# The rows of negated maxima are put into the query ring by SyncE instead of GpSimd, in a new order of work

## The chip, the core and the metric

The kernel runs on one core of a Trainium2 chip. The core has TensorE for matmuls, VectorE, ScalarE and GpSimd for everything element by element, SyncE, which only issues transfers here, and 16 transfer engines that all queues share. The metric is the device time of one execution in microseconds; the time of a kernel is the median of its runs.

## What is computed

Four transformer layers (L0 to L3) in float32 on an input of 2 batches x 1024 tokens x 256 features, each with self-attention, cross attention to 77 context tokens, and an MLP with 1024 hidden units. There are 16 heads of 16 features. L2's self-attention is in windows of 128 tokens, shifted by 64, and its cross attention keeps the 16 largest scores of each row. Cut to what matters:

```python
def _attn(q, k, v, mask):                      # L0; L1 and L3 alike, without a mask
    s = jnp.einsum('bqhd,bkhd->bhqk', q, k) * scale
    s = jnp.where(mask, s, jnp.finfo(s.dtype).min)
    a = jax.nn.softmax(s, axis=-1)
    return jnp.einsum('bhqk,bkhd->bqhd', a, v)
...
q, k, v = (qkv[:, :, :, 0], qkv[:, :, :, 1], qkv[:, :, :, 2])      # L2, windows of 128
scores = jnp.einsum('bnqhd,bnkhd->bnhqk', q, k) / jnp.sqrt(jnp.float32(D))
...
top_s, top_i = jax.lax.top_k(scores, TOPK)                         # L2, cross attention
attn = jax.nn.softmax(top_s, axis=-1)
...
x = x + gate[:, None] * attn_out                                   # then cross attention, then
h = jax.nn.gelu(x_norm2 @ W_mlp1 + b_mlp1)                         # the MLP (L2: silu(a) * b)
x = x + gate_m[:, None] * (h @ W_mlp2 + b_mlp2)
```

## The kernel before

**Attention, twice scored.** Queries and keys are split into three bfloat16 parts each, which fill 96 partitions (`PARTS`) of a slot of `q_ring` (5 slots) and `k_ring` (3 slots). The work goes in groups: 2 heads x 1024 tokens in self-attention (8 groups a batch and layer), 4 heads x 512 tokens in cross attention (4 groups for each half of a batch). For a group, TensorE first computes the scores with queries on the partitions (step `first`: L1385 in full attention, L1389 in windows, L1395 in cross attention), and VectorE takes the maximum of each row (`row_max`, L1745 to L1751). TensorE transposes the 16 x 128 maxima (step `max`, L1410), and ScalarE negates them (`neg_max`, L1564). GpSimd splits them into three bfloat16 parts (step `max_split`, L1868 to L1871). Then the step `max_put` copies each part, 16 x 128 values or 4 KB, into one partition of the group's slot of `q_ring`, beside the queries (L1876, three transfers; in L0's cross attention a fourth, of a mask row, L1878). `k_ring` has ones there, so that the second scores, with keys on the partitions (step `score`: L1417 in cross attention, L1422 in windows, L1429 in full attention, with L1428 for the mask), come out of the matmul with the maximum taken off. They wait for the semaphore of the slot, `max_in`. ScalarE takes their exponential (`probs`, L1570), TensorE multiplies by the values (step `pv`: L1456, L1459, L1462), ScalarE copies the result to `out_stage` (L1582, L1585), and SyncE writes it to device memory (step `put`, L1218). In L2's cross attention the top-k steps (L1405, then L1762 to L1781 on VectorE, and L1436 on TensorE) take the place of the first and second scores.

**What sets the order.** The program of each engine is a fixed list that a planner makes on the host. Each batch and layer is a set of threads; a thread asks for its next step with `do(kind, [(engine, us), ...], after=..., lat=...)`, where the microseconds and the latency are the planner's own costs. The planner repeatedly takes the engine with the earliest step that can begin, and on it, among the steps that can begin within `REACH[engine]` of that, the one of the lowest rank; `rank_of` adds a number by kind and layer (`RANK`) and, for the second batch, `LATER[l] + SECOND[kind]`. `DELAY` is the earliest time of a batch's layer norms. Each engine runs its list strictly in order; waits on semaphores stand in front of instructions. So an instruction that waits holds up everything behind it on its engine, and SyncE's list (loads of the rings, writes of split queries and keys, of `out_stage`, and the sums and reciprocals of the softmax) is one queue.

**Fillers.** Where the planner expects TensorE to sit idle, it writes matmuls of the identity into a free slot of PSUM (L1289, L1293), one for each `FILL_ONE` = 0.11 us of 70 to 80% of the gap:

```python
gap = at - self.free["PE"]
if gap < 0.4:
    return
...
s["fill_o"], ... = int((gap - 0.15) * 0.8 / FILL_ONE), ...
```

PSUM is used in three rings: `ring_a` (2 slots, emptied by VectorE), `ring_b` (3 slots, emptied by ScalarE) and `ring_c` (sums of full attention).

## Time and profile before

| | |
|---|---|
| median of 3 runs | 2908.04 us (2906.60, 2908.04, 2916.17) |
| the profiled execution | 2916.84 us, its span 2915.0 us |
| TensorE | busy 2728.5 us (94%), 15136 matmuls |
| VectorE / ScalarE | busy 1893.7 us (65%) / 1425.8 us (49%) |
| GpSimd | busy 590.3 us (20%) |
| transfers | 286.78 MB, 98 GB/s on average |
| mean granted clock of TensorE | 0.976 of full speed |

The rows below come from one profiled execution. A span begins at the first instruction. In a group, the last number is the time the engine sat idle just before those instructions. "SPq" and "POOLq" are the issuing of transfers by SyncE and GpSimd; "to landing" is from the issue to the semaphore. An engine's waits name what ended them.

### The profile page before, as it was taken

What the parts mean: (1) busy time and instruction counts of PE and PEld (TensorE: products, weight loads), DVE (VectorE), ACT (ScalarE), POOL (GpSimd) and SP (SyncE); (2) the same over time, 40 slices, a digit from 0 to 9 for tenths busy, and PEclk for the clock granted to TensorE, in tenths of its full rate; (3) what the DMA queues carried; (4) which work ended last, traced back from release to release, by engine and by line L of the source; (5) the groups of instructions that cost most, each with busy time, mean ns of one, the idle gap of its engine ahead of it and who ended that gap; (6) DMA issues with size and microseconds to landing.
All of it is one profiled execution on the core that took longest, in us unless ns stands there. A gap on an engine that the chain in (4) does not pass through costs nothing. (4 is left out here: it accounts for less than half of the span.)

```text
span 2915.0 us, 47676 instructions
## 1 busy us (share of the span) xinstructions
PE 2728.5 (94%) x15136; PEld 1351.8 (46%) x15136; DVE 1893.7 (65%) x4209; ACT 1425.8 (49%) x2579; POOL 590.3 (20%) x999
## 2 busy tenths in 40 slices
PE   8999999999989999999988888898999999999899
PEld 5444344335544424334455566656645323224456
DVE  5977388642574783866344889668974884885621
ACT  3455635574445583566644444333221674785441
POOL 2110001131331110331125323411020010112510
PEclk9999999999999999999998999999999999999899
DMA  6333122433452312233066516521420322123621
GB/s 207 69 104 107 41 72 71 112 89 98 144 172 53 114 51 67 91 115 95 22 186 186 167 50 195 146 85 60 147 60 1 116 60 52 45 61 108 183 92 38
DMA packets 268153, 286.78 MB, mean 98 GB/s; under 512 B 70665, under 2 KB 207243, under 8 KB 267275
## 3 DMA queue, kind: packets, MB, share of 16 engines
q1 hardware_dynamic: 256651, 282.28, 33.0%
q0 software_dynamic: 11264, 1.46, 0.3%
q8 instruction: 133, 2.18, 0.3%
q14 instruction: 105, 0.86, 0.1%
HBM read 167.43 MB, written 114.72 MB: 97 GB/s over the span
## 5 line engine op out<-in xcount | busy, mean ns | idle before, releaser
L1570 ACT ACTIVATE probs<-ring_b 128x512 f32<-128x512 f32 (+1 forms) x1728 | 921.8, 599 | 457.9 <-PE ring_b L1429 359.9
L1748 DVE TENSOR_REDUCE row_max<-ring_a 128x1 f32<-128x1024 f32 x512 | 602.0, 1218 | 151.7 <-PE ring_a L1385 150.9
L1429 PE MATMUL ring_b<-q_ring,k_ring 100*128 100x512 bf16 x1536 | 526.8, 381 | 10.5 <-ACT probs L1570 2.8
L1385 PE MATMUL ring_a<-k_ring,q_ring 96*128 96x512 bf16 x1536 | 450.1, 383 | 27.9 <-DVE row_max L1748 16.1
L1462 PE MATMUL ring_c<-probs,v_and_ones 128*17 128x512 f32 x3072 | 402.0, 599 | 1.8 <-ACT probs L1570 1.2
L1745 DVE CUSTOM_DVE_ANT_0 w_mlp<-ring_a,w_mlp 128x1024 bf16<-128x1024 f32 x256 | 302.1, 1222 | 49.6 <-PE ring_a L1385 48.4
L1868 POOL CAST neg_max_parts<-neg_max 16x128 bf16<-16x128 f32 x112 | 37.6, 336 | 1392.1 <-ACT neg_max L1564 1141.3
L1429 PEld LDWEIGHTS ring_b<-q_ring,k_ring 100*128 100x128 bf16 x1536 | 145.7, 97 | 349.9 <-issue 241.5
L1385 PEld LDWEIGHTS ring_a<-k_ring,q_ring 96*128 96x128 bf16 x1536 | 135.5, 98 | 250.5 <-issue 153.6
L1485 PE MATMUL ring_b<-h_feat,w_mlp 128*128 128x512 f32 x512 | 230.3, 595 | 1.4 <-ACT h_feat L1541 0.8
L1497 PE MATMUL ring_a<-w_mlp 128*128 128x256 f32 x1024 | 226.1, 380 | 5.0 <-DVE w_mlp L1803 2.4
L1799 DVE TENSOR_TENSOR x_tok<-x_tok,ring_a 128x512 f32<-128x512 f32 x96 | 65.6, 684 | 242.7 <-PE ring_a L1497 153.0
L1588 ACT ACTIVATE w_mlp<-ring_b,bias_cols 128x512 f32<-128x512 f32 x128 | 87.8, 688 | 249.1 <-PE ring_b L1485 248.6
L1497 PEld LDWEIGHTS ring_a<-w_mlp 128*128 128x128 f32 x1024 | 193.0, 190 | 35.6 <-issue 9.6
L1428 PE MATMUL ring_b<-w_mlp 128*128 128x512 bf16 x512 | 194.8, 381 | 1.1 <-DMA q_ring<-neg_max_parts 0.6
L1751 DVE TENSOR_REDUCE row_max<-ring_a 128x8 f32<-128x616 f32 (+1 forms) x128 | 111.4, 900 | 103.1 <-PE ring_a L1395 82.2
L1876 POOL DMA_DIRECT2D q_ring<-neg_max_parts x336 | 167.3, 502 | 39.1 <-POOL neg_max_parts L1871 29.8
L1554 ACT ACTIVATE raw<-ring_b,bias_cols 128x512 f32<-128x512 f32 (+1 forms) x104 | 69.0, 664 | 179.3 <-PE ring_b L1342 175.8
L1485 PEld LDWEIGHTS ring_b<-h_feat,w_mlp 128*128 128x128 f32 x512 | 95.4, 190 | 118.4 <-issue 109.4
L1697 DVE TENSOR_TENSOR raw<-raw,split 128x512 f32<-128x512 f32 (+1 forms) x104 | 69.9, 672 | 105.8 <-ACT split L1558 104.2
L1289 PE MATMUL ring_b<-ident_f 128*128 128x256 bf16 x939 | 131.7, 281 | 0.0
L1342 PE MATMUL ring_b<-h_feat,w_qkv 128*128 128x512 f32 x256 | 126.2, 622 | 1.5 <-issue 1.0
(143 smaller groups left out, 3346.4 us busy)
## 6 DMA issues: line engine op xcount, KB each, us to landing
q_ring<-scr_q SPq DMA_DIRECT2D x128, 384.0 KB, 4.3
scr_q<-split SPq DMA_DIRECT2D x64, 384.0 KB, 2.6
k_ring<-scr_k SPq DMA_DIRECT2D x64, 384.0 KB, 5.0
scr_q<-split SPq DMA_DIRECT2D x64, 256.0 KB, 3.0
scr_out<-out_stage SPq DMA_DIRECT2D x128, 128.0 KB, 2.5
scr_out<-out_stage SPq DMA_DIRECT2D x64, 256.0 KB, 2.4
h_feat<-scr_out SPq DMA_DIRECT2D x56, 256.0 KB
reciprocals<-scr_recip SPq DMA_DIRECT2D x56, 256.0 KB
```

What stands on the lines that cost most here:

```text
L1289: mm(ps[:, 0:2 * P], IDF[:].bitcast(bf16)[:, 0:P], IDF[:].bitcast(bf16), start=True, stop=True)
L1342: last = mm(ps[:, 0:s.width], w[:, k, at + s.hh * P:at + (s.hh + 1) * P], src[:, k, 0:s.width], start=k == 0, stop=k == KF - 1)
L1385: last = mm(ps[:, half * BLOCK:(half + 1) * BLOCK], q[0:PARTS, h, t * P:(t + 1) * P], k_view(g)[0:PARTS, h, half * BLOCK:(half + 1) * BLOC ...
L1428: mm(ps[:, :], IDB[:], MASKT[:, s.kt, q0:q0 + BLOCK], start=True, stop=False)
L1429: last = mm(ps[:, :], k_view(g)[0:ROWS, h, s.kt * P:(s.kt + 1) * P], q[0:ROWS, h, q0:q0 + BLOCK], start=not g.masked, stop=True)
L1462: last = mm(rows, VA[:, u.kt, g.heads[tile % 2], :], probs, start=u.kt == 0, stop=u.last)
L1485: last = mm(ps[:, 0:BLOCK], w1[:, k, at:at + P], HT[:, k, s.b, s.blk * BLOCK:(s.blk + 1) * BLOCK], start=k == 0, stop=k == KF - 1)
L1497: last = mm(ps[:, t * FEAT:(t + 1) * FEAT], HID[:, k, tok:tok + P], W2[:, k, :], start=k == 0, stop=k == HIDDEN // P - 1)
L1570: f(PT[0:n, s.pt, :], ps[0:n, :], ACT.Exp, **kw).then_inc(b_evac, 1)
L1745: v.tensor_tensor_reduce(out=JUNK[:, k, :], in0=ps, in1=MASKQ[:, t, :], scale=1.0, scalar=-3.4e38, op0=ALU.add, op1=ALU.max, accum_out=NM[ ...
L1748: v.tensor_reduce(NM[:, s.nm, s.u:s.u + 1], ps, AX.X, ALU.max).then_inc(a_evac, 1)
L1876: pool.dma_start(QR[PARTS + 1 + j:PARTS + 2 + j, g.q, :], MS[:, s.ms, j, :]).then_inc(max_in[g.q], 16)
```

## The change

`max_put` moves from GpSimd's list to SyncE's. SyncE waits for the split (`max_split`) and issues the same three or four transfers. The planner's costs of the step are 1.05 us (1.4 us with the mask row) on SyncE instead of 1.67 (2.15) on GpSimd, and a latency of 1.8 us (cross attention 2.2) instead of 1.9 (2.6). The tables that set the order are other ones throughout.

```diff
 RANK = dict(
-    init=(9.3, 10.7, 9.3, 11.3),
+    init=(15.9, 9.8, 3.8, 5.8),
...
-REACH = dict(PE=0.0, ACT=0.0, DVE=0.05, POOL=0.0, SP=0.2)
-DELAY = (7.5, 100)
...
-LATER = (-7, -6.5, -5, -40)
+REACH = dict(PE=0.0, ACT=0.05, DVE=0.05, POOL=1.2, SP=0.0)
+DELAY = (7.5, 7.5)
...
+LATER = (-29, -24.5, -35, -35)
...
-        s = yield do("max_put", [("POOL", 2.15 if g.edge else 1.67)], after=[d], lat=2.6 if g.cross else 1.9, g=g, ms=ms, of=d)
+        s = yield do("max_put", [("SP", 1.4 if g.edge else 1.05)], after=[d], lat=2.2 if g.cross else 1.8, g=g, ms=ms, of=d)
...
+                elif s.kind == "max_put":
+                    g = s.g
+                    sp.wait_ge(max_split, s.of.msplit_n + 1)
+                    for j in range(3):
+                        sp.dma_start(QR[PARTS + 1 + j:PARTS + 2 + j, g.q, :], MS[:, s.ms, j, :]).then_inc(max_in[g.q], 16)
+                    if g.edge:
+                        sp.dma_start(QR[PARTS:PARTS + 1, g.q, :], KR[PARTS:PARTS + 1, 0, :]).then_inc(max_in[g.q], 16)
...
-                elif s.kind == "max_put":
-                    g = s.g
-                    for j in range(3):
-                        pool.dma_start(QR[PARTS + 1 + j:PARTS + 2 + j, g.q, :], MS[:, s.ms, j, :]).then_inc(max_in[g.q], 16)
-                    if g.edge:
-                        pool.dma_start(QR[PARTS:PARTS + 1, g.q, :], KR[PARTS:PARTS + 1, 0, :]).then_inc(max_in[g.q], 16)
```

In the changed file, lines of TensorE, ScalarE, VectorE and GpSimd stand 7 further down (before `max_put` on GpSimd), and the put is at L1213.

GpSimd's list, in L1's cross attention of the second batch, first half of its tokens (four groups, two shown), before:

```order
L1868 CAST neg_max_parts<-neg_max 16x128
L1869 TENSOR_TENSOR neg_max<-neg_max,neg_max_parts 16x128
L1870 CAST neg_max_parts<-neg_max 16x128
L1871 TENSOR_TENSOR neg_max_parts<-neg_max,neg_max_parts 16x128
L1876 DMA q_ring<-neg_max_parts 1x16x128 x3
L1868 CAST neg_max_parts<-neg_max 16x128
```

and now:

```order
L1875 CAST neg_max_parts<-neg_max 16x128
L1876 TENSOR_TENSOR neg_max<-neg_max,neg_max_parts 16x128
L1877 CAST neg_max_parts<-neg_max 16x128
L1878 TENSOR_TENSOR neg_max_parts<-neg_max,neg_max_parts 16x128
L1875 CAST neg_max_parts<-neg_max 16x128
```

The three transfers are gone from between two splits. SyncE's list at the same place now (`scr_q` to `q_ring` is a load of the ring, `out_stage` to `scr_out` an output, `scr_recip` to `reciprocals` the broadcast reciprocals of a softmax):

```order
L1202 DMA q_ring<-scr_q 96x4x512
L1225 DMA scr_out<-out_stage 64x512 x2
L1257 DMA reciprocals<-scr_recip 128x1x64
L1257 DMA reciprocals<-scr_recip 128x1x448
L1213 DMA q_ring<-neg_max_parts 1x16x128 x3
L1225 DMA scr_out<-out_stage 64x512 x2
L1213 DMA q_ring<-neg_max_parts 1x16x128 x3
L1202 DMA q_ring<-scr_q 96x4x512
L1213 DMA q_ring<-neg_max_parts 1x16x128 x3
L1225 DMA scr_out<-out_stage 64x512 x2
L1213 DMA q_ring<-neg_max_parts 1x16x128 x3
```

The puts now stand between loads of the ring and outputs. Of the 112 puts, 33 stand right behind an output, 15 right behind a load and 12 right behind another put; right behind a put stands a load 31 times, an output 23 times and another put 12 times.

TensorE's list, early in L2's cross attention of the first batch (`topk_scores`, with `w_mlp` the MLP of the second batch, which runs beside it), before:

```order
L1405 MATMUL ring_a<-ctx_keys,q_ring 128x77 x8
L1497 MATMUL ring_a<-w_mlp 128x256 x16
L1436 MATMUL ring_b<-ident_f,topk_scores 77x128 x8
L1474 MATMUL ring_a<-w_out,h_feat 128x256 x4
L1289 MATMUL ring_b<-ident_f 128x256 x6
L1405 MATMUL ring_a<-ctx_keys,q_ring 128x77 x8
L1293 MATMUL ring_b<-ident_f 128x256 x39
L1436 MATMUL ring_b<-ident_f,topk_scores 77x128 x8
L1293 MATMUL ring_a<-ident_f 128x256 x4
L1405 MATMUL ring_a<-ctx_keys,q_ring 128x77 x8
```

and now:

```order
L1412 MATMUL ring_a<-ctx_keys,q_ring 128x77 x8
L1492 MATMUL ring_b<-h_feat,w_mlp 128x512 x14
L1443 MATMUL ring_b<-ident_f,topk_scores 77x128 x4
L1296 MATMUL ring_a<-ident_f 128x256 x3
L1443 MATMUL ring_b<-ident_f,topk_scores 77x128 x4
L1504 MATMUL ring_a<-w_mlp 128x256 x16
L1412 MATMUL ring_a<-ctx_keys,q_ring 128x77 x8
```

Between the scores of these groups stand 3 fillers (L1296) instead of 49 (L1289, L1293), and 30 matmuls of the MLP instead of 16. Counted over the whole listing, TensorE has 1705 fillers now (848 at L1296 and 486 at L1300 into ring b, 136 and 235 into ring a) where it had 1760, and otherwise the same matmuls. The fillers before the top-k scores (L1405) fall from 181 to 93, those before the first scores of full attention (L1385) rise from 374 to 498. ScalarE loads an activation table 33 times instead of 35.

## Rows read from the trace of the kernel before

**Rows 1.** The page: busy time of each engine; TensorE's clock in 40 slices, in tenths.
```profile
PE 2728.5 (94%) x15136; PEld 1351.8 (46%) x15136; DVE 1893.7 (65%) x4209; ACT 1425.8 (49%) x2579; POOL 590.3 (20%) x999
...
PEclk9999999999999999999998999999999999999899
```

**Rows 2.** Groups by line: fillers; shapes, count, busy us, mean ns, idle before.
```profile
L1289 PE MATMUL ring_b<-ident_f 128*128 128x256 bf16 x939 | 131.7, 281 | 0.0
...
L1293 PE MATMUL ring_b<-ident_f 128*128 128x256 bf16 x514 | 66.0, 279 | 0.1
...
L1293 PE MATMUL ring_a<-ident_f 128*128 128x256 bf16 x205 | 28.7, 285 | 0.0
...
L1289 PE MATMUL ring_a<-ident_f 128*128 128x256 bf16 x102 | 19.0, 281 | 0.0
```

**Rows 3.** Waits of TensorE: what it waited for, total us, times, longest.
```profile
PE ring_b L1422 <- DMA q_ring<-neg_max_parts: 18.3, 7, 3.6
...
PE ring_b L1417 <- DMA q_ring<-neg_max_parts: 11.5, 8, 3.4
...
PE ring_a L1395 <- DMA q_ring<-scr_q: 5.2, 3, 2.4
...
PE ring_a L1405 <- DMA q_ring<-scr_q: 4.9, 2, 3.0
...
PE ring_b L1422 <- ACT probs L1570: 2.9, 3, 2.4
...
PE ring_a L1395 <- DMA q_ring<-k_ring: 2.9, 1, 2.9
```

**Rows 4.** The same, of 1457 to 1603 us, then of 2690 to 2790 us.
```profile
PE ring_b L1422 <- DMA q_ring<-neg_max_parts: 11.8, 4, 3.6
...
PE ring_b L1417 <- DMA q_ring<-neg_max_parts: 8.2, 4, 3.4
```

**Rows 5.** Timeline of GpSimd in cross attention: start, us, what, idle before.
```profile
1565.60 0.28 POOL L1868 CAST neg_max_parts<-neg_max 16x128 bf16<-16x128 f32 x1
...
1567.52 1.48 POOL L1876 DMA_DIRECT2D q_ring<-neg_max_parts  x3 [0.29 <-POOL neg_max_parts L1871]
1569.00 0.28 POOL L1868 CAST neg_max_parts<-neg_max 16x128 bf16<-16x128 f32 x1
```

**Rows 6.** Three slices: stretch, length, busy us and counts, clock, transfer share, GB/s.
```profile
1530.40:1603.20 72.80, 61.61 (x522) 36.65 (x519) 32.15 (x55) 35.59 (x74) 38.08 (x77) 0.86 0.62 186
2040.50:2113.40 72.90, 65.98 (x437) 46.29 (x436) 71.42 (x322) 15.23 (x25) 6.12 (x5) 0.91 0.47 147
2696.40:2769.20 72.80, 59.22 (x401) 32.99 (x399) 48.70 (x98) 32.12 (x63) 37.86 (x76) 0.89 0.62 183
```

**Rows 7.** GpSimd's issues: group by line; transfers with KB each, us to landing.
```profile
L1876 POOL DMA_DIRECT2D q_ring<-neg_max_parts x336 | 167.3, 502 | 39.1 <-POOL neg_max_parts L1871 29.8 <-issue 7.9 <-POOL x_tok L1860 0.6
...
q_ring<-neg_max_parts POOLq DMA_DIRECT2D x336, 4.0 KB, 2.0
...
q_ring<-k_ring POOLq DMA_DIRECT2D x16, 4.0 KB, 2.3
```

**Rows 8.** SyncE's issues: ns least, median, most; then us to landing.
```profile
L1202 SPq DMA_DIRECT2D q_ring<-scr_q x128: 304/330/2499, 63.0 to 2763.2; - x128
...
L1205 SPq DMA_DIRECT2D q_ring<-k_ring x16: 502/572/597, 493.5 to 856.4; - x16
...
scr_out<-out_stage SPq DMA_DIRECT2D x128, 128.0 KB, 2.5
...
q_ring<-k_ring SPq DMA_DIRECT2D x16, 4.0 KB, 4.0
```

**Rows 9.** Timeline of SyncE's queue: three issues of a split.
```profile
1557.47 2.12 SPq L1175 DMA_DIRECT2D scr_q<-split  x3
```

**Rows 10.** Waits of SyncE's queue, the longest in total.
```profile
SPq L1175 <- DVE split L1699: 562.1, 83, 119.3
```

**Rows 11.** Transfer queues: packets, MB, share of the 16 transfer engines.
```profile
q0 software_dynamic: 11264, 1.46, 0.3%
```

More of the change, by code:

```diff
@@ L283 @@
 RANK = dict(
-    init=(9.3, 10.7, 9.3, 11.3),
-    mod=(2.1, -3, 3.8, 5.8),
-    prep=(4.6, -12, -4, 4.6),
-    out=(-3, -12, -12, -12),
-    ctx=(3.1, 20, 5.1, 7.1),
-    load=(20, -1.2, 0.8, -3.2),
-    cross_f=(11.3, 6.1, 5.7, 3.1),
-    cross_s=(6.3, -1.1, -4.2, 1.0),
-    mlp=(9.0, 8.0, 4.0, -1.4),
-    self_f=(-12, 18.8, -12, 11.8),
-    self_pv=(15, 24, 7.1, 24),
-    self_s=(-9.8, 8.2, -5.8, 8.2),
-    tk=(10.1, 0.1, -12, 9.9),
-    tk_s=(-0.5, 6.1, -9.2, -5.2),
-    win_f=(-6, -12, -4, 0),
-    win_s=(10.5, 8.5, 7.5, 6.5),
-)
-REACH = dict(PE=0.0, ACT=0.0, DVE=0.05, POOL=0.0, SP=0.2)
-DELAY = (7.5, 100)
-SECOND = dict(init=-15, mod=-9, prep=-4, out=4, ctx=-24, load=-14, cross_f=7,
-              cross_s=13, mlp=-3, self_f=-3, self_pv=24, self_s=-8, tk=-5, tk_s=-20,
-              win_f=-19, win_s=4)
-LATER = (-7, -6.5, -5, -40)
+    init=(15.9, 9.8, 3.8, 5.8),
+    mod=(-3.7, -3.7, 1.5, 17.7),
+    prep=(11.6, -11, -9, 5.9),
+    out=(3.0, -0.7, 3, -6.7),
+    ctx=(10.0, 3.0, 10.0, 6.2),
+    load=(-2.2, -2.2, 4.8, 2.8),
+    cross_f=(2.1, 3.1, 4.1, 0.1),
+    cross_s=(7.8, 10.8, 12.8, 0.8),
+    mlp=(7.9, 6.7, 6.9, -0.1),
+    self_f=(-4.0, 23, 1.8, 4.4),
+    self_pv=(18, 19, -4.8, 19),
+    self_s=(-7.8, 15, 22, 3.2),
+    tk=(13.2, -3, -8, 11.2),
+    tk_s=(-8, 6.9, -4.3, -12),
+    win_f=(5.5, 11.9, -6, 5.5),
+    win_s=(0.8, 10.5, -2.2, 10.5),
+)
+REACH = dict(PE=0.0, ACT=0.05, DVE=0.05, POOL=1.2, SP=0.0)
+DELAY = (7.5, 7.5)
+SECOND = dict(init=12, mod=24, prep=6, out=9, ctx=-24, load=-17, cross_f=0,
+              cross_s=17, mlp=-14, self_f=15, self_pv=24, self_s=-22, tk=13, tk_s=-6,
+              win_f=9, win_s=24)
+LATER = (-29, -24.5, -35, -35)
 FILL_ONE = 0.11
```

## The prediction

> **What bounds the kernel now.** The page's busy shares come first: TensorE is busy for 2728.5 of 2915.0 us, VectorE for 65% and ScalarE for 49% [rows 1]. TensorE sets the pace, and the time is its useful work, which the change leaves alone, plus its filler matmuls, plus its idle time, 2915.0 - 2728.5 = 186.5 us. The fillers come second, in the groups by line: 939 + 514 + 205 + 102 = 1760 matmuls on the identity, busy for 131.7 + 66.0 + 28.7 + 19.0 = 245.4 us, 0.139 us each of pipelined busy time [rows 2] (the 281 ns of one run into the next). A filler stands where the planner expects a gap; it is idle time with another name. So only 245.4 + 186.5 = 432 us can move at all. Third, TensorE's waits: on the rows of negated maxima it waits 18.3 + 11.5 = 29.8 us in 15 waits, before the second scores of the window stage (L1422) and of cross attention (L1417) [rows 3]; eight of them, 11.8 us in four and 8.2 us in four, lie in two short stretches [rows 4]. That is all of the idle time that belongs to the moved transfers. GpSimd as a whole is busy for 20% of the span [rows 1], but in cross attention its work comes in bursts: from 1565.60 to 1569.00 us it does nothing but split and put, one group in 3.40 us, of which the puts are 1.48 us and a gap before them 0.29 us [rows 5]. Last, the slices: where these waits are thick, TensorE's granted clock is low, 0.86 at 1530 to 1603 us and 0.89 at 2696 to 2769 us [rows 6]; elsewhere it is mostly at its upper level, 2.4 GHz (nine tenths or more in nearly all slices) [rows 1].
>
> **Fillers.** The listing of the changed kernel has 848 + 486 + 235 + 136 = 1705 fillers, 55 fewer. 55 x 0.139 us = -7.7 us. Top-k cross attention gives the largest piece: there matmuls of the other batch's MLP now stand where fillers stood. This term assumes that a gap which the planner no longer expects is gone; it is instructions counted and priced by their row. Bounds: -7.7 us, and 0 if each comes back as idle time.
>
> **The path of one put.** Before, from the last split instruction to the landing, a group takes 0.29 us, three issues of 0.49 us (1.48 us), and a median of 2.0 us to land [rows 5, 7]. For an issue by SyncE the nearest rows are 0.33 us, the median of a load of the ring, and 0.57 us, the median of the one transfer of the same 4 KB into the same tile that SyncE issues already (L1205) [rows 8]; three issues of a split in a busy stretch took 2.12 us [rows 9]. Three issues cost 1.0, 1.7 or 2.1 us. The path is then shorter by 0.29 + 1.48 - 1.0 = 0.77 us, or longer by 2.12 - 1.77 = 0.35 us. I take 0.4 us shorter, between the quiet price and that of L1205, the transfer most like it. Over 15 waits this is -6.0 us, but something else is late next: the score also waits for ring b, which ScalarE empties (2.9 us before L1422 are such waits already) [rows 3]. I book half, -3.0 us, with ends of -12 and +5.
>
> **What GpSimd gets back.** It loses 352 issues (336 of the parts, 16 of the edge row), 167.3 us for the parts [rows 7]. Almost all lie beside TensorE's work and cost nothing. In a burst the next group's split starts 1.48 us earlier, so its period falls from 3.40 to 1.9 us, and a group that is late by backlog is up to 1.5 us less late. Waits that are latency and not backlog gain nothing here. I take two late groups, one in each short stretch, -3 us; ends 0 and -12 (eight waits).
>
> **What SyncE has to carry.** SyncE gets 352 issues, by the prices above 116 to 200 us, and each of the 112 puts first waits for its split. Queued behind it are the loads of q_ring, the writes of out_stage and of split, and the reciprocals; in the order the next step after a put is a load 31 times and an output 23 times. TensorE waited for loads of the ring that SyncE issues 5.2 + 4.9 + 2.9 = 13.0 us in 6 waits [rows 3]. If a put stood ahead of each, it would be 1.0 to 1.7 us later: +6 to +10 us. Much of what SyncE holds was waiting anyway (it sat 562.1 us on splits in 83 waits) [rows 10], so I take two of the six, +3 us; ends 0 and +10. That a put waits for something ahead of it in SyncE's queue belongs here too: 33 of 112 stand right behind an output that waits for ScalarE.
>
> **Landing.** I take no change, 2.0 us. The nearest rows disagree. GpSimd's 4 KB edge row lands in 2.3 us [rows 7]; SyncE's 4 KB row into the same tile takes 4.0 us, while SyncE's outputs of 128 KB land in 2.5 us [rows 8]. L1205 is always issued just after a 384 KB load, which only 15 of the 112 puts are, so I stay near the outputs. The ends are -0.5 and +2.0 us for a put, on 15 waits -8 and +30 us. The Trainium skill, "DMA: Bandwidth & Descriptors", section "Specifications", gives about 1 us to the first byte for a transfer from GpSimd and about 0.6 us for one from SyncE; by that, as an estimate, each put would land 0.4 us earlier and the sum would be 6 us lower. The two edge rows, 2.3 against 4.0 us, do not bear it out behind a large load.
>
> **At nothing.** Two table loads fewer on ScalarE (35 to 33 in the listing), which is half idle.
>
> **Sum.** -7.7 - 3.0 - 3 + 3 = -10.7 us on the profiled execution, 2916.84 us. That execution is 8.8 us above the median of the three runs (2908.04), though one of them took 2916.17; the difference is applied to the median: 2908.0 - 10.7 = 2897.3 us.
>
> **Rival 1, slower: the rows wait behind loads.** GpSimd's queue carries these 4 KB rows and nothing else, 352 transfers with 1.46 MB in the whole run [rows 11]. On SyncE's a row follows whatever was issued before it. If puts land like L1205, 1.7 us later than GpSimd's edge row, 15 waits grow by 26 us: 2897.3 + 25.5 = 2923 us. For it: 4.0 against 2.3 us for the same transfer; the low-clock stretches, where the waits are, move 183 to 186 GB/s with the transfer engines 62% busy [rows 6]. Against it: the 2.5 us of the outputs. It decides from a landing of 2.0 + 10.7 / 15 = 2.7 us, where the gain is gone, and is slower beyond the bound from 3.3 us. The Trainium skill, same page, section "Queues, rings and completion order", says that a transfer engine takes turns between the queues it has work for, packet by packet; by that rule a small transfer has a turn of its own on GpSimd's queue and loses it on SyncE's, which speaks against this change. The two medians agree with it in sign.
>
> **Rival 2, no change: the gaps move.** 186.5 - 29.8 = 157 us of idle time has nothing to do with the maxima. The order is new everywhere, and 7% more of that cancels the sum: 2908 us. For it: the fillers before L1385 rise (374 to 498) while those before the top-k scores fall (181 to 93), so gaps are moved as much as closed; VectorE is busy 71.42 of 72.9 us at 2040 to 2113 us [rows 6], and no order of TensorE helps there.
>
> **Rival 3, a larger gain.** The waits on the puts go by half, -15 us instead of -6, SyncE costs nothing, and the clock in their stretches rises: at 0.93 instead of 0.86 the 61.6 us of busy time in that slice are some 5 us less [rows 6]. -7.7 - 15 - 5 = -28 us, 2880 us.
>
> **Rival 4, the put is not earlier.** SyncE is held at an earlier instruction when the split is done, so that path and burst gain nothing and each second wait grows by 1 us (+7), on top of +3: 2908.0 - 7.7 + 10 = 2910 us; with the fillers coming back as idle time 2918 us.
>
> **Numbers.** A measurement of this kernel can tell about 0.3%, 8.7 us, from no change. Forecast 0.38 (own range 2888 to 2906), rival 2 0.27, rival 3 0.17, rival 1 0.12, rival 4 0.06. Faster by over 0.3%, below 2899.3 us: 0.28 of the forecast's 0.38 and rival 3, 0.45. Slower by over 0.3%, above 2916.8 us: rival 1, half of rival 4 and 0.03 of rival 2, 0.18. Within: 0.37. The range for 8 in 10 is 2874 to 2926 us: it takes in rivals 1 and 3, the -8 us end of the landing and the +10 us end of SyncE together with it.
>
> **What would show it.** In the profile after: 1705 fillers at 0.14 us; TensorE's waits on the rows of the maxima a few us below 29.8; landing of the 336 transfers near 2.0 us; their issues by SyncE 0.33 to 0.57 us each; TensorE's waits on loads of the ring 13 to 19 us; GpSimd's splits in cross attention under 3.40 us apart; a clock above 0.86 in that slice. A landing above 2.7 us makes the sum wrong through rival 1; waits on the maxima as before with idle time near 194 us mean rival 2.

## The result and the profile after

The changed kernel takes 2961.44 us (median of 4 runs, 2945.42 to 2965.27), the kernel before beside it 2911.37 us (median of 4, 2906.6 to 2916.17). The ratio is 1.0161 with a 95% interval of 1.0119 to 1.0204: slower by 50 us, where 10.7 us less had been forecast, and outside the range of 2874 to 2926 us. The profiled execution of the changed kernel has a span of 2959.3 us against 2915.0.

The page of the changed kernel, busy time of each engine and TensorE's granted clock in 40 slices (tenths), as in [rows 1]:

```profile
PE 2736.4 (92%) x15081; PEld 1344.1 (45%) x15081; DVE 1904.7 (64%) x4209; ACT 1422.8 (48%) x2577; POOL 411.3 (14%) x647
...
PEclk9999999999989999999997999999999999999899
```

TensorE is idle for 2959.3 - 2736.4 = 222.9 us, before 186.5. The groups by line give the fillers, as in [rows 2]: shapes, count, busy us, mean ns, idle before.

```profile
L1296 PE MATMUL ring_b<-ident_f 128*128 128x256 bf16 x848 | 115.8, 276 | 0.0
...
L1300 PE MATMUL ring_b<-ident_f 128*128 128x256 bf16 x486 | 64.1, 285 | 0.0
...
L1300 PE MATMUL ring_a<-ident_f 128*128 128x256 bf16 x235 | 32.3, 286 | 0.0
...
L1296 PE MATMUL ring_a<-ident_f 128*128 128x256 bf16 x136 | 24.5, 286 | 0.0
```

These are 1705 fillers with 236.7 us, 8.7 us fewer. So the 44.3 us by which the span grew split into three terms: fillers -8.7, idle time +36.4, and +16.6 for all other matmuls, which are the same work as before (2736.4 - 236.7 = 2499.7 us against 2728.5 - 245.4 = 2483.1) and so take longer for another reason. One is the clock: the mean granted clock is 0.976 before and 0.973 now, which is (1 - 0.976) x 2915.0 = 70 us and (1 - 0.973) x 2959.3 = 80 us of lost clock, so the clock gives at most 10 of the 16.6 us. No run shows what the rest is. The prediction had the first term and none of the other two.

The waits of TensorE (what it waited for, total us, times, longest), as in [rows 3]:

```profile
PE ring_b L1314 <- DVE x_norm L1661: 34.3, 13, 11.2
PE ring_b L1424 <- DMA q_ring<-neg_max_parts: 22.4, 7, 10.6
PE ring_b L1429 <- DMA q_ring<-neg_max_parts: 16.6, 13, 4.0
...
PE ring_b L1492 <- issue: 8.6, 2, 7.9
PE ring_b L1436 <- DMA q_ring<-neg_max_parts: 8.4, 4, 7.1
```

With 1.4 us in two waits at L1435, TensorE now waits 22.4 + 16.6 + 8.4 + 1.4 = 48.8 us in 26 waits for the rows of the maxima. Before, its waits on them came to 31.1 us in 17 (the 29.8 us in 15 of [rows 3] and two small ones). The x_norm row has grown by 9.3 us; in the kernel before it was

```profile
PE ring_b L1307 <- DVE x_norm L1654: 25.0, 12, 7.0
```

and its longest wait now, 11.2 us, stands at the very start of the program. Rows that end on "issue", for which the profile names no releaser, have grown by 17 us, from 5.1 us in 10 waits to 22.1 us in 15. The longest, 7.9 us before the MLP at L1492, ends at 1901.47 us, 0.1 us after the 2 MB of MLP weights have landed that SyncE issued at 1893.15 us (8.2 us to landing); the kernel before has no such wait, and the changed order has it with GpSimd issuing the puts too (7.2 us, experiment 3). The rows of the maxima (+17.7 us), the "issue" rows and the x_norm row are more than the 36.4 us of new idle time, and smaller rows fell.

**The start.** SyncE's loads of the second batch's x, the first statistic on VectorE, and the first transposes of the normalised x on TensorE, from the timeline of the changed kernel (start, us, what, idle before and its cause):

```profile
14.54 1.64 SPq L1082 DMA_DIRECT2D x_tok<-in_x  x2
...
21.48 1.41 DVE L1651 BATCH_NORM_STATS2 bn_stats<-x_tok 128x6 f32<-128x256 f32 x4 [17.29 <-DMA x_tok<-in_x]
...
26.32 1.97 PE L1314 MATMUL ring_b<-ident_f,x_norm 128*128 128x128 f32 x8 [11.17 <-DVE x_norm L1661]
```

The statistic and the transposes in the kernel before:

```profile
6.33 1.40 DVE L1644 BATCH_NORM_STATS2 bn_stats<-x_tok 128x6 f32<-128x256 f32 x4 [2.13 <-DMA bias_cols<-in_cols]
...
16.37 1.97 PE L1307 MATMUL ring_b<-ident_f,x_norm 128*128 128x128 f32 x8 [1.87 <-DVE x_norm L1654]
```

VectorE starts 15.15 us later and TensorE's first transposes 9.95 us later. The diff holds the reason in one line, DELAY = (7.5, 7.5) for (7.5, 100): the second batch may now start at once, one of its statistics stands first on VectorE, and its x is issued by SyncE only at 14.54 us, behind weights, tables and masks of the first batch. The planner books no dependency of that statistic on the load, so its order looked fine, and the prediction did not go through the start.

**The put.** SyncE's issues of the parts, ns least, median, most, then us to landing, against [rows 7]:

```profile
L1213 SPq DMA_DIRECT2D q_ring<-neg_max_parts x336: 502/589/1824, 109.3 to 2824.4; - x168
...
DMA to landing us min/median/max: 1.6/1.8/8.5
```

The landing is 0.2 us shorter in the median. The issue is 0.589 us, the price of L1205 [rows 8] and not that of a load; three of them are 1.77 us, where the planner books 1.05. And SyncE is not always there: matching each of the 112 puts with its split in the trace, 32 begin over 0.5 us after the split is done, up to 6.3 us, 73 us in all. GpSimd's puts before were not always prompt either: 16 began over 0.5 us after their split, 45 us in all. The longest wait of the trace is such a put. Timeline of the changed kernel at 2780 us, GpSimd's last split instructions, SyncE's queue and TensorE:

```profile
2780.32 0.42 POOL L1878 TENSOR_TENSOR neg_max_parts<-neg_max,neg_max_parts 16x128 bf16<-16x128 f32 x1
...
2781.55 0.46 SPq L1136 DMA_DIRECT2D w_mlp<-in_w  x1
...
2782.11 1.43 SPq L1202 DMA_DIRECT2D q_ring<-scr_q  x1
...
2783.59 1.48 SPq L1148 DMA_DIRECT2D row_biases<-in_ob  x1
...
2785.12 1.84 SPq L1213 DMA_DIRECT2D q_ring<-neg_max_parts  x3
...
2794.92 1.07 PE L1424 MATMUL ring_b<-q_ring,ctx_keys 100*77 100x512 bf16 x2 [10.56 <-DMA q_ring<-neg_max_parts]
```

The split is done at 2780.74 us. SyncE first issues weights of the MLP, a load of the ring and a bias, and comes to the put at 2785.12, 4.38 us late; behind those loads the three parts of this put take 5.7 to 8.5 us to land, and TensorE stands for 10.56 us.

**The clock.** Six stretches of the changed kernel: stretch, length, then busy us and counts of TensorE, its weight loads, VectorE, ScalarE and GpSimd, the granted clock, transfer share, GB/s.

```profile
1570.00:1600.00 30.00, 21.74 (x244) 15.60 (x242) 14.04 (x20) 14.63 (x30) 9.10 (x24) 0.94 0.67 204
1600.00:1630.00 30.00, 28.04 (x146) 10.51 (x147) 7.53 (x11) 14.35 (x29) 5.59 (x16) 0.52 0.46 135
...
1890.00:1920.00 30.00, 19.20 (x80) 12.29 (x78) 8.82 (x22) 1.68 (x3) 6.56 (x5) 0.89 0.40 126
1920.00:1950.00 30.00, 29.98 (x106) 15.71 (x105) 22.73 (x88) 11.54 (x18) 2.50 (x3) 1.00 0.68 197
...
2780.00:2800.00 20.00, 9.40 (x75) 6.53 (x74) 8.46 (x14) 3.77 (x8) 3.75 (x8) 0.74 0.79 205
2800.00:2820.00 20.00, 16.54 (x129) 8.26 (x126) 11.36 (x24) 10.41 (x23) 11.11 (x22) 0.83 0.43 132
```

In 1570 to 1600 us TensorE is busy for 21.74 of 30 us, and in the next 30 us it runs at 0.52 of its full clock, which is its lower level of 1.2 GHz nearly throughout, although it is then busy for 28.04 us. In 2780 to 2800, with the wait just shown, and behind it, the clock is 0.74 and 0.83. In these two places the clock is lost where TensorE had stood idle a good part of the time just before, so that there a wait costs its own length and some of the work after it. It is not so everywhere: in 1890 to 1920 us TensorE is busy for only 19.20 of 30 us, at 0.89, and in the next 30 us the clock is 1.00. How the loss is shared among waits these rows do not tell.

### The profile page after: what moved, and what is told of

Same layout as the page of the kernel before. It is cut to its first block and busy times, and to the rows that moved or that the text cites. A ratio compares the mean times of both kernels' runs of the same rounds, so it can differ in the third digit from the quotient of the medians.

```text
span 2959.3 us, 47583 instructions
## 1 busy us (share of the span) xinstructions
PE 2736.4 (92%) x15081; PEld 1344.1 (45%) x15081; DVE 1904.7 (64%) x4209; ACT 1422.8 (48%) x2577; POOL 411.3 (14%) x647
## 5 line engine op out<-in xcount | busy, mean ns | idle before, releaser
L1492 PE MATMUL ring_b<-h_feat,w_mlp 128*128 128x512 f32 x512 | 232.4, 599 | 8.8 <-issue 8.6
L1435 PE MATMUL ring_b<-w_mlp 128*128 128x512 bf16 x512 | 194.5, 380 | 2.0 <-DMA q_ring<-neg_max_parts 1.4
L1492 PEld LDWEIGHTS ring_b<-h_feat,w_mlp 128*128 128x128 f32 x512 | 96.4, 192 | 124.8 <-issue 119.3
L1481 PE MATMUL ring_a<-w_out,h_feat 128*128 128x256 f32 x512 | 126.2, 399 | 8.3 <-DVE row_max L1755 5.0
L1548 ACT ACTIVATE h_feat<-ring_b,mod_cols 128x512 f32<-128x512 f32 (+1 forms) x92 | 66.1, 757 | 136.0 <-PE ring_b L1314 135.6
L1469 PEld LDWEIGHTS ring_c<-probs,v_and_ones 128*17 128x17 f32 x3072 | 52.2, 95 | 153.7 <-ACT probs L1577 87.4
```

The lines of the kernel that those rows point to most:

```text
L1435: mm(ps[:, :], IDB[:], MASKT[:, s.kt, q0:q0 + BLOCK], start=True, stop=False)
L1469: last = mm(rows, VA[:, u.kt, g.heads[tile % 2], :], probs, start=u.kt == 0, stop=u.last)
L1481: last = mm(ps[:, t * FEAT:(t + 1) * FEAT], HT[:, k, s.b, tok:tok + P], WO[:, s.wo.slot, k, :], start=k == 0, stop=k == KF - 1)
L1492: last = mm(ps[:, 0:BLOCK], w1[:, k, at:at + P], HT[:, k, s.b, s.blk * BLOCK:(s.blk + 1) * BLOCK], start=k == 0, stop=k == KF - 1)
```

## The experiments

The theories at their start: (A) the start, through DELAY; (B) the price of SyncE's three issues, above the plan's; (C) SyncE's being late at the place, held by what is ahead in its queue; (D) the order of work made anew, whoever issues; (E) the landing (rival 1). E is already against the trace: 1.8 us in the median, and in the two stretches in which TensorE waits most, 2.7 us at 1450 to 1650 us (3.3 before) and 2.3 us at 2650 to 2800 (2.9 before). Single puts land late, like the one at 2785 us with 8.5 us, but single puts of GpSimd did so before, up to 6.8 us. Nor does the issuer set the median: with an order kept, it is 2.0 us by GpSimd and 2.1 by SyncE in the order of before, 1.9 and 1.8 us in the changed order (the kernels of experiments 3 and 4).

Ratios are to the runs of the kernel before on the same chips.

### 1. The second delay back

```diff
-DELAY = (7.5, 7.5)
+DELAY = (7.5, 100)
```

> The changed kernel with DELAY = (7.5, 100) again, so that the second batch's layer norms are not planned before 100 us. Theory start: in the changed kernel VectorE's first instruction of the loop is a statistic of the second batch, whose input lands only at 21 us, and all of TensorE is 13.6 us behind from its first 110 us on. This kernel then loses that lag: 13 us faster than the changed kernel (about 2948 us against 2961), VectorE's first statistic at 6 us, not 21. Theory slack: the late start is caught up later or replaced by another wait, since the planner lays out everything anew: within 4 us of the changed kernel.

2941.84 us (2938.08 to 2944.56), ratio 1.0100, interval 1.0079 to 1.0121: 20 us less than the changed kernel. The first transposes are back at their place:

```profile
5.99 1.41 DVE L1651 BATCH_NORM_STATS2 bn_stats<-x_tok 128x6 f32<-128x256 f32 x4 [1.80 <-DMA bias_cols<-in_cols]
...
16.36 1.97 PE L1314 MATMUL ring_b<-ident_f,x_norm 128*128 128x128 f32 x8 [2.41 <-DVE x_norm L1661]
```

All its runs lie below all of the changed kernel's. The order of everything was planned anew with it, so the 20 us need not be the start alone: 13 had been expected for it. The waits on the parts stay near those of the changed kernel, 45.2 us in 24 (17.7 + 16.5 + 10.4 and a small one). Some 54 matmul records are missing from this trace, so its split into idle and busy is not used here.

### 2. The second batch's x loaded early, order kept

```diff
+                    x_load(1, 0)
+                    x_load(1, 1)
...
-                    x_load(1, 0)
-                    x_load(1, 1)
```

The two loads now stand right behind those of the first batch, ahead of the masks.

> The changed kernel, all planned orders kept; only the loads of the second batch's x are issued by SyncE at the very start, right behind the first batch's. Theory (the statistic of the second batch stands first on VectorE and waits 17.3 us for its x): VectorE's first statistic comes before 12 us in place of 21.5, TensorE's first x_norm transposes near 18 to 20 in place of 26.3, and the kernel takes 8 to 14 us less than 2961.4: about 2950. Rival (the late start is made up for in the loads behind it, and the 20 us that the delay gave back came from the remade order): within 3 us of 2961.

2950.64 us (2941.23 to 2960.35), ratio 1.0118, interval 1.0093 to 1.0143: 11 us less than the changed kernel, by medians. The statistic still waits, but less, and TensorE's first transposes come at 18.86 us:

```profile
14.01 1.41 DVE L1651 BATCH_NORM_STATS2 bn_stats<-x_tok 128x6 f32<-128x256 f32 x4 [9.83 <-DMA x_tok<-in_x]
...
18.86 1.97 PE L1314 MATMUL ring_b<-ident_f,x_norm 128*128 128x128 f32 x8 [2.72 <-DVE x_norm L1661]
```

The first statistic came later than the 12 us expected, and no run shows why; the transposes and the median time are as expected. This run changes nothing but the place of two loads, and its profile has 209.9 us of idle time, 13.0 less. But that execution took 2960.35 us, hardly less than the changed kernel's 2961.15: its busy time is 12.3 us longer, at a mean clock of 0.967 instead of 0.973. The executions of this kernel spread over 19 us, those of the changed one over 20, and the two intervals overlap. So shown are 13 us of idle time; that they are worth about 10 us of the 50 is the likeliest reading of the medians and not clear of the noise, and so is what the remade order gave back beside them.

### 3. The changed order, the parts issued by GpSimd

```diff
-                elif s.kind == "max_put":
-                    g = s.g
-                    sp.wait_ge(max_split, s.of.msplit_n + 1)
-                    for j in range(3):
-                        sp.dma_start(QR[PARTS + 1 + j:PARTS + 2 + j, g.q, :], MS[:, s.ms, j, :]).then_inc(max_in[g.q], 16)
...
+                    for j in range(3):
+                        pool.dma_start(QR[PARTS + 1 + j:PARTS + 2 + j, g.q, :], MS[:, s.ms, j, :]).then_inc(max_in[g.q], 16)
```

The added lines stand in GpSimd's branch, right behind its split.

> The changed kernel with every engine's list as it is, but the three (or four) transfers of a put are issued by GpSimd right behind its split, and SyncE skips them. Theory put: what the changed kernel loses after the start (44 - 14 = 30 us) comes mostly from SyncE, where one issue takes 0.59 us (median) and the planner booked 0.35: about 15 to 25 us faster than the changed kernel, 2936 to 2946 us, TensorE's waits on the rows of the maxima fall from 48.8 us towards 30 us. Theory order: the loss belongs to the new order, whoever issues: 2955 us or more, waits on the maxima about as long.

> Both edits: DELAY = (7.5, 100) and the puts issued by GpSimd behind their splits, other tables as in the changed kernel. If start and put are the two causes and add up, this is 13 us plus 15 to 25 us below the changed kernel, 2925 to 2935 us, and what is left above the kernel before (2911 us) is the order. If the two overlap, it is no faster than the better of the two alone.

The first keeps every list of the changed kernel, the second those with the delay back. They take 2977.19 us (ratio 1.0223, 1.0204 to 1.0241) and 2968.09 us (1.0192, 1.0160 to 1.0223). Both forecasts for the put miss (2936 to 2946 and 2925 to 2935 us); the first kernel falls where "theory order" put it, at 2955 us or more with waits on the maxima about as long. So in an order that was planned for SyncE, SyncE is the better issuer, by 16 and 26 us. TensorE's waits on the rows of the maxima, with GpSimd issuing each put 0.3 us behind its split, in the first kernel:

```profile
PE ring_b L1422 <- DMA q_ring<-neg_max_parts: 22.0, 11, 5.2
PE ring_b L1417 <- DMA q_ring<-neg_max_parts: 19.8, 9, 4.6
...
PE ring_b L1429 <- DMA q_ring<-neg_max_parts: 11.8, 6, 5.0
```

These are 53.6 us in 26 waits, where SyncE has 48.8 us in 26. So the long waits on the maxima come with the new order, whoever issues; only the longest of them, 10.6 us against 5.2 here, is SyncE's. That GpSimd has no room in this order for 1.5 us of issues behind each split would explain the 16 us, but no run shows it.

### 4. The move alone

```diff
-[("POOL", 2.15 if g.edge else 1.67)], after=[d], lat=2.6 if g.cross else 1.9
+[("SP", 1.4 if g.edge else 1.05)], after=[d], lat=2.2 if g.cross else 1.8
```

with the tables of ranks of before. In the first run the planner makes its order anew with this price; in the second the lists of before are kept and each put is set into SyncE's list at its planned time.

> The kernel before with the move alone: puts on SyncE in plan and program, all tables that set the order (RANK, REACH, DELAY, SECOND, LATER) as before. Theory put: the move costs 15 to 25 us by itself, 2926 to 2936 us against 2911, with waits on the rows of the maxima up from 31 us. Theory order: the move is harmless or a small gain, 2900 to 2914 us, as the prediction had it; the loss is in the tables.

> The kernel before with every list as it is, except that each put is taken out of GpSimd's list and stands in SyncE's list at the time that the plan of before gave it. It is the move alone, without a new plan. In the changed kernel's order the puts were worth 16 to 26 us on SyncE against GpSimd (2961 against 2977, 2942 against 2968). Theory mover: SyncE is the better issuer as such, so here too it gains, 2890 to 2905 us. Theory fit: an order is good only with the issuer and price that it was planned for, so the move costs here what it gains there, 2920 to 2935 us against 2911. Theory neutral: within 0.3% of the kernel before.

2969.09 us (ratio 1.0190, 1.0167 to 1.0212) with 1859 fillers in the listing, and 2933.58 us (1.0072, 1.0050 to 1.0095) with 1760. The second falls where "theory fit" put it, the first outside both of its forecasts (2926 to 2936, 2900 to 2914). So the move costs 20 us in an order that fitted GpSimd, and replanning with the old tables costs 36 us more. The tables of the change are right for the move, and are worth 2969 - 2942 = 27 us once the start is left out; with them the kernel is still 28 us above before.

With the lists of before kept, TensorE's largest waits on the maxima are

```profile
PE ring_b L1432 <- DMA q_ring<-neg_max_parts: 15.1, 6, 5.8
...
PE ring_b L1427 <- DMA q_ring<-neg_max_parts: 7.7, 4, 3.9
```

23.7 us in 13 with two small rows, less than the 31.1 us in 17 with GpSimd, although 41 of the 112 puts begin over 0.5 us after their split, 108 us in all, more than in the changed order (32 puts, 73 us). So the lateness of SyncE is there, but in sum TensorE does not wait for it; the 20 us come from elsewhere. Order and issuer side by side, median time and TensorE's waits on the maxima (two profiled executions where there are two numbers):

| order of | puts by GpSimd | puts by SyncE |
|---|---|---|
| before | 2913.8 us; 31.1 and 27.9 us | 2933.6 us; 23.7 and 23.4 us |
| changed | 2977.2 us; 53.6 us | 2961.4 us; 48.8 and 47.1 us |
| changed, delay back | 2968.1 us; 54.9 us | 2941.8 us; 45.2 us |

SyncE lowers these waits in each order, and the changed order raises them by 22 to 25 us with either issuer. Read down the column of SyncE, the 50 us are 20 for the move and 28 for the tables (the last 2 lie between runs of the kernel before on other chips), and of these 28 the delay gives back 20, so that the other tables lose 8.

### 5. The planner told the true price

```diff
-[("SP", 1.4 if g.edge else 1.05)]
+[("SP", 2.36 if g.edge else 1.77)]
```

on the kernel with the delay back.

> As e1 (the changed kernel with DELAY = (7.5, 100)), and the planner's price of a put on SyncE set to what the trace shows, three or four issues of 0.59 us, 1.77 and 2.36 us instead of 1.05 and 1.4; the order is planned anew by this. Its list has 1881 fillers against 1711 in e1. Theory price: the wrong price is what makes the order of e1 late, and a plan with the right one is faster in spite of the fillers, 2925 to 2935 us. Theory tables: the tables of ranks fit one set of prices only, and with another the plan has more gaps and they are real: 170 fillers more are 24 us, 2950 to 2970 us.

2961.76 us (ratio 1.0166, 1.0138 to 1.0194), 20 us slower than with the wrong price. The waits of TensorE on parts fall to 18.9 us in 15 (8.9 in 6 at their largest row), but loads of the ring are now late (15.6 us in 9 at L1402, 4.8 in 5 in the changed kernel), and the listing has 1881 fillers for 1711:

```profile
PE ring_b L1314 <- DVE x_norm L1661: 23.6, 11, 6.2
PE ring_a L1402 <- DMA q_ring<-scr_q: 15.6, 9, 4.0
PE ring_a L1481 <- DVE h_feat L1800: 12.2, 5, 5.7
...
PE ring_b L1429 <- DMA q_ring<-neg_max_parts: 8.9, 6, 4.0
```

This is as "theory tables" had it (2950 to 2970 us): tables that were set under one price gave a worse order under another, though it was the true one. The test says nothing for or against B, since it changes the order everywhere.

### 6. The number of issues

```diff
-                    for j in range(3):
+                    for j in range(2):
```

on the kernel with the delay back and its order kept: the third part is left out, neither transferred nor waited for. The other run adds two transfers to each put, into rows that nothing reads, and the score waits for all five.

> As e1, but SyncE puts only the first two of the three parts (the third part is left out, its row stays zero), every list else as in e1. A put then takes two issues, about 1.18 us, near the 1.05 us of the plan. Theory price: the excess of a put over its planned price is most of what e1 still loses (27 us against the kernel before), so this is 10 to 20 us faster than e1, 2922 to 2932 us. Theory elsewhere: the 112 issues less, 66 us of SyncE, lie beside other work: within 4 us of e1 (2942 us).

> As e1, but with five transfers a put: the three parts and two copies of them into rows that nothing reads; every list else as in e1. It doubles the excess of a put over its planned price and more. Theory price: 20 to 40 us slower than e1, 2962 to 2982 us, twice the step from three issues to two. Theory elsewhere: within 6 us of e1.

2924.87 us (2918.11 to 2928.93, 10 runs; ratio 1.0039, 1.0027 to 1.0051) and 3038.23 us (1.0437, 1.0408 to 1.0466). Two, three and five issues give 2925, 2942 and 3038 us, 17 us for the third and 48 for each of the next two. The first is as "theory price" had it (2922 to 2932 us), the second 56 us above its range (2962 to 2982). TensorE's waits on the parts go the same way, 35.9 us in 16 (15.4 + 12.5 + 8.0), 45.2 in 24, and at five issues:

```profile
PE ring_b L1426 <- DMA q_ring<-neg_max_parts: 28.0, 9, 9.5
PE ring_b L1431 <- DMA q_ring<-neg_max_parts: 27.7, 13, 4.4
PE ring_b L1438 <- DMA q_ring<-neg_max_parts: 21.5, 16, 7.2
```

The longest wait hardly cares (9.0, 9.6, 9.5 us): it is the one that theory C explains. The many small ones grow with the issues, to 84.6 us in 42 in all, and at five issues the waits on loads of the ring grow as well, from 11 to 33 us. This spoke for B; but it changes the number of transfers and of issues together.

### 7. The third part by GpSimd

```diff
-                    for j in range(3):
+                    for j in range(2):
...
+                    pool.dma_start(QR[PARTS + 3:PARTS + 4, s.g.q, :], MS[:, s.ms, 2, :]).then_inc(max3_in[s.g.q], 16)
```

The loop is SyncE's, the added line GpSimd's, behind its split. Three transfers as before, two issuers; once on the kernel with the delay back, once on the one with x loaded early.

> The changed kernel with the second delay back at 100, SyncE issuing parts one and two and GpSimd the third, right behind its own split. Theory (the number of issues on SyncE sets the loss): as with two parts alone (2924.9), plus at most some 3 us for GpSimd's issue: 2922 to 2930. Rival (the third part costs whoever issues it, because it is the data of the put that comes late): near 2942, as with all three on SyncE.

> The run with the second batch's x loaded early and, on top, the third part issued by GpSimd behind its split. If start and issues of SyncE are two separate losses they add up: about 11 us for the start and 17 for the third issue off 2961.4, so 2925 to 2940, likeliest 2933. If GpSimd's issue costs as much in this order as SyncE's, near the run with x early alone, about 2950.

2938.27 us (2935.6 to 2939.41; ratio 1.0073, 1.0054 to 1.0093) and 2942.31 us (2939.21 to 2950.16; 1.0093, 1.0077 to 1.0109). These are 4 and 8 us less than with three issues on SyncE, each within its noise but both the same way, and not the 17 that leaving the part out gave. Both miss what theory B expected of them (2922 to 2930 and 2925 to 2940 us), the second by 2 us. The waits on the parts do fall as if the third were gone, 34.5 us in 14, the longest rows being

```profile
PE ring_b L1429 <- DMA q_ring<-neg_max_parts: 17.1, 5, 9.5
...
PE ring_b L1434 <- DMA q_ring<-neg_max_parts: 12.7, 8, 3.9
```

A second execution has 38.7 us in 16. So the third issue on SyncE is worth 7 to 11 us of waits and some 4 to 8 us of time. The remaining 10 us or so of the 17 belong to the third part wherever it is issued, and no run shows what in it costs them.

### 8. One part by SyncE in the order of before

```diff
-                    for j in range(3):
+                    for j in range(2):
...
+                    sp.wait_ge(max_split, s.of.msplit_n + 1)
+                    sp.dma_start(QR[PARTS + 3:PARTS + 4, g.q, :], MS[:, s.ms, 2, :]).then_inc(max3_in[g.q], 16)
```

Here the loop is GpSimd's and the added lines are SyncE's.

> The kernel before, its order of every engine kept; only the third of the three parts is issued by SyncE, at the time the planner gives the put, the first two stay with GpSimd. Theory (SyncE's issue costs 0.589 us each, of which a chain in an unprepared order pays the excess): one issue in place of three moves a third of what moving all three did (2933.6 against 2913.8), so about +7 us; against that GpSimd issues one part fewer, 0.48 us on the path to the max itself, 336 times, of which the moves seen so far have given back little: 2905 to 2921, likeliest 2914. Rival (the parts are better shared, since two issuers work side by side): the last part lands 0.5 us sooner on each put, and the kernel is under 2905. If it is above 2925, SyncE's being late at the place, and not its price per issue, is what costs.

2924.38 us (2918.34 to 2931.11, 12 runs), ratio 1.0028, interval 1.0016 to 1.0041: 8 us more, and 3 us above the range expected. Since 8 us are about a third of the whole move (+20), the number fits a price per issue, and the 2925 us that were to speak for lateness are not passed. No gain from GpSimd's saved 0.48 us is seen. SyncE begins the third part over 0.5 us after the split in 36 of 112 puts, up to 6.5 us, 89 us in all. So SyncE's lateness does not need three issues; this run doesn't show what it costs. No version here is faster than the kernel before.

### 9. Idle time and clock, second executions

Four kernels were profiled again, unchanged, since the clock's term was half of some differences.

> The kernel before, a second profiled execution. The first had 186.5 us of TensorE idle, 247.5 us of fillers and 2481.0 us in all other matmuls. If the clock's share belongs to the order: other matmuls 2478 to 2485 again, idle within 4 us. If it belongs to the single execution: other matmuls anywhere from 2480 to 2505.

> The changed kernel, a second profiled execution. The first had 222.9 us idle, 238.8 us of fillers and 2497.6 us in other matmuls. By the order: other matmuls 2494 to 2502 again, idle 219 to 227. By the single execution: other matmuls anywhere from 2480 to 2510, idle within 4 us all the same, since waits come of the order and of prices.

> All three parts issued by SyncE in before's order, a second profiled execution; the first had 191.9 us idle, 247.8 us of fillers and 2491.9 us in other matmuls. By the order: other matmuls 2488 to 2496, so that half of what this move costs is the clock. By the single execution: outside that.

> The changed kernel with the second delay at 100 and the third part issued by GpSimd, a second profiled execution; the first had 193.4 us idle, 236.4 us of fillers and 2507.0 us in other matmuls. By the order: idle 190 to 197 and other matmuls 2503 to 2511 again, and the third issue, taken from SyncE, gives 10 us of idle time that the clock takes back. By the single execution: idle 190 to 197, other matmuls back near 2497.

TensorE's span split into idle time, fillers and other matmuls, us, first and second execution (fillers here with 8 warm-up matmuls of 2.1 us on the same identity):

| kernel | span | idle | fillers | other |
|---|---|---|---|---|
| before | 2915.0, 2910.5 | 186.5, 189.7 | 247.5, 247.5 | 2481.0, 2473.3 |
| changed | 2959.3, 2952.2 | 222.9, 219.8 | 238.8, 234.2 | 2497.6, 2498.2 |
| move in before's order | 2931.6, 2924.4 | 191.9, 185.8 | 247.8, 251.0 | 2491.9, 2487.6 |
| third part by GpSimd, delay back | 2936.8, 2931.4 | 193.4, 203.1 | 236.4, 235.9 | 2507.0, 2492.4 |

Of the four times of the other matmuls one falls within the bounds given for the order (changed), one 0.4 us outside (the move in before's order), and two well outside. Neither theory holds alone, and two numbers lie outside what either allowed: 2473.3 us of other matmuls before, and 203.1 us of idle time in the last row, for 190 to 197. Part of this is the records: in each second trace 54 or 55 of the 512 matmuls with the mask row are missing, which makes its busy time some us too short and its idle time too long, so that second executions are best compared with second ones. Of one kernel, the other matmuls swing by 1 to 15 us and idle time by 3 to 10 us in these traces, so that a difference of 10 us in one profile is no evidence; this is why the 10 us of experiment 7 can't be followed further. Yet before and changed stand apart in both: changed minus before is idle +36.4 and +30.1, fillers -8.7 and -13.3, other +16.6 and +24.9, by means +33.3, -11.0 and +20.7, sum +43.0. The move in before's order adds 10.9 and 14.3 us to the other matmuls, 12.6 by means, and, by these two pairs, nothing to the idle time (188.9 against 188.1 us). From the mean granted clocks (0.976 and 0.979 before, 0.973 and 0.972 changed, 0.972 and 0.971 for the move) the lost clock grows by 10 and 22 us for the changed kernel and by 12 and 24 us for the move. So for the move, where TensorE's list is the same, the clock can be all of the 12.6 us; for the changed kernel it is at most 16 of the 20.7. A second look at the waits of the changed kernel gives the same places:

```profile
PE ring_b L1314 <- DVE x_norm L1661: 33.7, 14, 9.6
PE ring_b L1424 <- DMA q_ring<-neg_max_parts: 19.0, 5, 9.1
PE ring_b L1429 <- DMA q_ring<-neg_max_parts: 17.6, 11, 3.8
```

## Why the prediction was wrong

**Fillers, right.** 1705, as listed, for -7.7 us; measured -8.7 in the profiled execution and -11 by the means of two. The assumption that such a gap is gone did not hold: idle time rose by more than the fillers fell.

**The first step that failed: the new order was priced by its fillers alone.** The time was taken as "its useful work, which the change leaves alone", plus fillers and idle time, and every term behind the fillers was worked out on the 15 waits that the old order had; rival 2 let the gaps move, and saw no loss in it beyond the gain. The runs showed a loss instead. TensorE's waits on the maxima are 48.8 us where 31.1 stood, and they are 53.6 us in the same order with GpSimd issuing, so the +18 us come with the order; with the "issue" rows (+17 us) and x_norm (+9 us, most of it at the start) they more than make up the 36.4 us of idle time that no term had. In time, the tables cost 28 us with SyncE issuing (2961.4 against 2933.6).

**The path of one put and what GpSimd gets back: the waits as booked, the gain in time wrong.** The step took 0.4 us shorter. Measured, it is 0.29 + 1.48 + 2.0 = 3.8 us before and 1.77 + 1.8 = 3.6 us after where SyncE is free: 0.2 us shorter, not far off, as 0.589 us is the price of L1205 and the landing 0.2 us shorter. Both terms booked -6 us on waits, and with before's order kept the waits on the maxima do fall, by 7.4 and 4.5 us in the two executions. What failed is that TensorE would be done sooner by it: idle time is as before, since other waits grew by as much, the other matmuls are 12.6 us longer, and the kernel is 20 us slower. GpSimd lost 590.3 - 411.3 = 179 us of work in the changed kernel, and no run shows a gain of time from it. Where SyncE has other steps ahead, the put begins late, 32 times over 0.5 us; rival 4 named this and gave it 0.06. The timeline shows it behind the one wait of 10.56 us; in sum it is not what raised the waits.

**What SyncE has to carry, too high.** The +3 us were booked on loads of the ring behind a put. Those waits did not grow: 4.8 + 4.5 + 3.0 + 2.3 = 14.6 us in 13 waits, against the 13.0 us and 1.6 us more at L1417 before. With an order kept, they grew only at five issues a put (experiment 6). The put behind the loads, which the step named in its last sentence and did not price, is late as said.

**Landing, right in the median, and rival 1 wrong** as a general mechanism: 1.8 for 2.0 us. The Trainium skill, "DMA: Bandwidth & Descriptors", section "Specifications", has the first byte of a SyncE transfer 0.4 us earlier than GpSimd's; between the two traces the difference is 0.2 us, but with the order kept it is -0.1 and 0.1 us, so no run here shows it. By its section "Queues, rings and completion order", a transfer engine takes turns between the queues it has work for; from that the prediction had a put lose its own turn on SyncE's queue, but the medians do not show that, and single puts land late from either queue, up to 8.5 us by SyncE and, in the second execution of the kernel before, 7.6 us by GpSimd.

**Not in the prediction: the start,** 10 us at TensorE's first transposes, from DELAY, a constant in the diff that no term spoke of. With the order kept it is 13 us of idle time and, by medians within their noise, 11 us of time. The listing showed the second batch's statistic first on VectorE; its load had to be looked up in SyncE's queue. With the order remade, setting DELAY back gives 20 us.

**Not in the prediction: the other matmuls, +17 and +25 us.** The clock gives at most 10 and 22 us of it. Rival 3 had the clock as a gain where waits shrink; in the move alone the waits on the maxima shrank, idle time stayed, and the clock fell.

**What stays open.** About 28 us remain above before with the delay back, 20 for the move and 8 for the tables. The 20 us of the move in before's order are shown; experiment 9 finds 12.6 of them in longer matmuls and none in idle time, by two pairs, each of which swings by 4 to 8 us. Why the same list of TensorE loses clock when the waits on the maxima shrink, what makes the other matmuls of the changed order longer beside the clock, and what in the third part costs the 10 us that no issuer explains, the runs do not settle. A SyncE list with the puts set ahead of weight loads, the direct test of what its lateness costs, was not tried.

## What to carry to other kernels

An order and the assignment of work to engines have to be judged apart. Keep the order and move the work, and keep the work and change the order; here the move alone cost 20 us in one order and gained 16 to 26 us in another, and the waits that one would have blamed on the new issuer were there with the old one too. In four of the six kernels here that kept an order and changed the issuer of some or all parts the time rose by 8 to 26 us, and none of the six beat the kernel before. A fall in the waits that a change aims at is not yet a gain: they fell by 7 us in the move alone. Moving small, urgent transfers to the queue that issues all bulk loads also gives up their place in line; read how late that queue gets to its steps. When a diff carries a table of constants, walk through the first 30 us of each engine for what the new constants let in, and check that each first instruction has its data.

## What the runs showed of the hardware

SyncE's issue of a 4 KB transfer between on-chip tiles took 0.589 us in the median, GpSimd's of the same transfer 0.484 us, and 0.33 us a load of the ring by SyncE: the issuer's advantage that the load rows suggested was not there. Where both issued parts of each put, GpSimd's issue took 0.525 us and SyncE's 0.587. In the kernels where one engine issued all three parts, the landing took 1.8 to 2.1 us in the median, whichever it was. TensorE's clock was 0.52 for 30 us behind a stretch with 28% idle time, and 1.00 for 30 us behind another with 36%. And the same list of TensorE, with puts by another issuer and no more idle time, had its matmuls 12.6 us longer, at a mean clock of 0.972 and 0.971 instead of 0.976 and 0.979.
